# Two transformer layers on eight cores: accumulator copies ahead of norm work on VectorE, and casts, weight loads and adds at the stage borders in another order

## The diff under test

1. In attention, at the step where both fall, VectorE does `ep_copy` ahead of the unit work (`ahead`: norm maximum, evacuations).
2. The casts of `wd` in attention 0: five instead of eight beside the norm, the first at row block 11 instead of 3; afterwards one at every unit, 64 in all instead of 60. The late list in the expert stage falls from 12 casts to the 8 of `wu`, issued after the adds of groups 0 to 3, none ahead of the first add.
3. The first quarter of the shared weights is loaded at the end of attention 0, the second at row blocks 4, 7 and 10 of the output projection (before: all six between 3 and 14).
4. In the expert stage the second half's shared weights are issued quarter by quarter ahead of the adds of groups 6 and 7 (before: after both).
5. Layer 1's V weights are issued within the last expert, ahead of the last adds; VectorE evacuates the last group after the first row block's statistics instead of after two blocks of statistics and a normalise.
6. Buffers get other places in SBUF, so that these loads find theirs free.

```diff
@@ layout
-    k.xr = [V((80 + 4 * i) * KB, D, F32) for i in range(4)]
-    k.xh = [V((96 + 2 * i) * KB, D) for i in range(2)]
-    k.bvr = V(100 * KB, D, BF16, 1)
-    k.wv = [V(off * KB, DC * 512)... for off in (188, 102)]
+    k.xr = [V((88 + 4 * i) * KB, D, F32) for i in range(4)]
+    k.xh = [V((104 + 2 * i) * KB, D) for i in range(2)]
+    k.bvr = V(202 * KB, D, BF16, 1)
+    k.wv = [V(off * KB, DC * 512)... for off in (192, 80)]
...
-    k.slot = [V((160 + 8 * i) * KB, 4096) for i in range(5)] + [V(80 * KB, 4096)]
+    k.slot = [V(off * KB, 4096) for off in (192, 80, 160, 168, 128, 184)]
@@ a_first
     a_stats(k, v, l, 0)
+    a_normalise(k, v, l, 0)
     a_stats(k, v, l, 1)
-    a_normalise(k, v, l, 0)
@@ ab_dve
         j, kc = l * NP * 4 + g // 16 - 1, g % 16
+        if g >= 16 and kc == 2:
+            ep_copy(j)
         ahead(g)
-        if g >= 16:
-            if kc == 2:
-                ep_copy(j)
-            elif kc in (4, 6, 8):
-                ep_rest(j, (kc - 4) // 2)
+        if g >= 16 and kc in (4, 6, 8):
+            ep_rest(j, (kc - 4) // 2)
@@
+def values_weights(k, g, l):
+    for h in range(2):
+        g.dma_start(out=k.wv[h], in_=k.dram[f"wv{l}"][h]...).then_inc(k.wv_ld[h], 16)
+        if h == 0:
+            g.dma_start(out=k.bvr, in_=k.dram[f"bv{l}"]).then_inc(k.bv_ld, 16)
-EARLY_CASTS = [3, 5, 7, 9, 11, 13, 14, 15]
+EARLY_CASTS = [11, 12, 13, 14, 15]
@@ ab_gp
     if l == 0:
         g.wait_ge(k.xr_ld[1], 16)
-    for h in range(2):
-        ...
+        values_weights(k, g, l)
...
-        if l == 0 and un % 10 < 9 and un < NU - 1:
-            cast(len(EARLY_CASTS) + un - 5 - un // 10)
+        if l == 0 and un < NU:
+            cast(len(EARLY_CASTS) + un - 5)
...
+        if l == 0 and un == NU - 1:
+            g.wait_ge(k.rp_q, NU)
+            for kind in range(3):
+                m_shared(k, g, 0, 0, kind)
@@ c_gp
-            if c == 3: ... wsg[0]; c == 6: wsu[0]; c == 9: wsd[0]
-            if c == 12: ... wsg[1]; c == 13: wsu[1]; c == 14: wsd[1]
+            if c in (4, 7, 10):
+                m_shared(k, g, 0, 1, (c - 4) // 3)
@@
-LATE = [(ex, q, 1) for ex in (14, 15) for q in range(4)] + [(15, q, 2) for q in range(4)]
+LATE = [(ex, q, 1) for ex in (14, 15) for q in range(4)]
@@ m_dve
-    a_first(k, v, 1)
+    a_stats(k, v, 1, 0)
     evac(NG - 1)
+    a_normalise(k, v, 1, 0)
+    a_stats(k, v, 1, 1)
@@
+def m_shared(k, g, half, q, kind):
+    dst, src = ((k.wsg, "wsg"), (k.wsu, "wsu"), (k.wsd, "wsd"))[kind]
+    g.dma_start(out=dst[q], in_=k.dram[src][2 * half + q]).then_inc(k.sh_ld[q], 16)
@@ m_gp
-    late(0)
-    late(1)
     for gr in range(6):
         m_add(k, g, gr)
-        if 2 * gr + 3 < len(LATE):
-            late(2 * gr + 2)
-            late(2 * gr + 3)
+        if 2 * gr + 1 < len(LATE):
+            late(2 * gr)
+            late(2 * gr + 1)
...
     gather(0)
     gather(1)
-    m_add(k, g, 6)
-    m_add(k, g, 7)
     for q in range(2):
         g.wait_ge(k.dn_mm, 56 + 4 * (q + 1))
         for kind in range(3):
-            shared(1, q, kind)
+            m_shared(k, g, 1, q, kind)
+        m_add(k, g, 6 + q)
...
+    g.wait_ge(k.up_mm, BASE[group_of("e", E - 2)] + 16)
+    values_weights(k, g, 1)
     m_add(k, g, group_of("e", E - 1))
@@ m_sp
-    s.wait_ge(k.wd_cv, 16 * (4 * E - 4))
+    s.wait_ge(k.wd_cv, 16 * 4 * E)
```

More of the change, by code:

```diff
@@ L158, in layout @@
     k.xln = V(0, DC * T).rearrange("p (i t) -> p i t", i=DC)
-    k.xr = [V((80 + 4 * i) * KB, D, F32) for i in range(4)]
-    k.xh = [V((96 + 2 * i) * KB, D) for i in range(2)]
-    k.bvr = V(100 * KB, D, BF16, 1)
-    k.wv = [V(off * KB, DC * 512).rearrange("p (i d) -> p i d", i=DC) for off in (188, 102)]
+    k.xr = [V((88 + 4 * i) * KB, D, F32) for i in range(4)]
+    k.xh = [V((104 + 2 * i) * KB, D) for i in range(2)]
+    k.bvr = V(202 * KB, D, BF16, 1)
+    k.wv = [V(off * KB, DC * 512).rearrange("p (i d) -> p i d", i=DC) for off in (192, 80)]
     k.v = [V(32 * KB + c * 3 * KB, NP * 192) for c in range(TC)]
@@ L175, in layout @@
     k.sq = [V((164 + i) * KB, 512) for i in range(4)]
-    k.wqk = [V((172 + 4 * i) * KB, 2048).rearrange("p (i c) -> p i c", i=DC) for i in range(2)]
-    k.cos, k.sin = V(180 * KB, T), V(184 * KB, T)
+    k.wqk = [V(off * KB, 2048).rearrange("p (i c) -> p i c", i=DC) for off in (172, 184)]
+    k.cos, k.sin = V(176 * KB, T), V(180 * KB, T)
     k.nat = [V((144 + 4 * i) * KB, D, F32) for i in range(2)]
     k.sgo = [V((156 + 2 * i) * KB, D) for i in range(2)]
-    k.sgi = [V((180 + 4 * i) * KB, D, F32) for i in range(2)]
+    k.sgi = [V((176 + 4 * i) * KB, D, F32) for i in range(2)]
     k.wo = V(188 * KB, DC * D).rearrange("p (i d) -> p i d", i=DC)
-    k.cr = [V(off * KB, D, F32) for off in (172, 176, 32, 36)]
+    k.cr = [V(off * KB, D, F32) for off in (172, 184, 32, 36)]
     k.x1 = [V((48 + 4 * i) * KB, D, F32) for i in range(3)]
@@ L199, in layout @@
     k.tmsk, k.tdif = V(203 * KB + 512, 2 * E, F32), V(203 * KB + 768, 2 * E, F32)
-    k.wsg = [V((112 + 8 * i) * KB, 4096) for i in range(2)]
-    k.wsu = [V((128 + 8 * i) * KB, 4096) for i in range(2)]
-    k.wsd = [V((144 + 8 * i) * KB, 4096) for i in range(2)]
-    k.slot = [V((160 + 8 * i) * KB, 4096) for i in range(5)] + [V(80 * KB, 4096)]
+    k.wsg = [V(off * KB, 4096) for off in (176, 120)]
+    k.wsu = [V(off * KB, 4096) for off in (152, 136)]
+    k.wsd = [V(off * KB, 4096) for off in (144, 112)]
+    k.slot = [V(off * KB, 4096) for off in (192, 80, 160, 168, 128, 184)]
     k.wh = [V((88 + 8 * i) * KB, 4096) for i in range(NHALF)]
@@ L208, in layout @@
     k.s2p = [V(off * KB, n * D).rearrange("p (j c) -> p j c", j=n)
-             for off, n in ((180, 4), (40, 4), (32, 4), (48, 4), (56, 6), (76, 8), (102, 2))]
+             for off, n in ((176, 4), (40, 4), (32, 4), (48, 4), (56, 6), (76, 8), (102, 2))]
     k.s2 = [part[:, j, :] for part in k.s2p for j in range(part.shape[1])]
@@ L526, in ab_dve @@
         v.tensor_scalar(k.a2[:], k.a2[:], 1.0 / HID1, None, ALU.mult).then_inc(k.a2_v, 1)
-EARLY_CASTS = [3, 5, 7, 9, 11, 13, 14, 15]
+def values_weights(k, g, l):
+    for h in range(2):
+        g.dma_start(out=k.wv[h], in_=k.dram[f"wv{l}"][h].rearrange("p (i d) -> p i d", i=DC)).then_inc(
+            k.wv_ld[h], 16)
+        if h == 0:
+            g.dma_start(out=k.bvr, in_=k.dram[f"bv{l}"]).then_inc(k.bv_ld, 16)
+EARLY_CASTS = [11, 12, 13, 14, 15]
 def ab_gp(k, g, l):
@@ L1171, in late @@
         ex, q, kind = LATE[i]
[L1172 to L1177, removed]
+        g.dma_start(out=k.wuc[i], in_=k.dram["wu"][ex, q]).then_inc(k.wl_cv, 16)
     g.wait_ge(k.c_lgt, TC)
```

## What the kernel has to compute

```python
x = x + attn0(layernorm(x))      # 16 heads of 64, rotary on q and k, softmax over 2048 keys
x = x + moe0(layernorm(x))       # 16 experts 1024 -> 2048 -> 1024, each takes its 256 best tokens
x = x + attn1(layernorm(x))      # 16 heads of 64, no rotary
x = x + ffn1(layernorm(x))       # 1024 -> 4096 -> 1024, weights alpha * sign(w)

# moe0, per sequence
scores = softmax(h @ gate_w.T)                       # top 256 tokens of each expert
eo = (gelu(xt @ Wg[e].T) * (xt @ Wu[e].T)) @ Wd[e].T * topk_w
out = scatter_add(eo) + (gelu(h @ Wsg.T) * (h @ Wsu.T)) @ Wsd.T   # routed + shared
```

## Where the time went without the edit

| | |
|---|---|
| time, 3 runs | 3715.79 us median (3627.29 to 3771.05) |
| profiled execution, its own time | 3607.55 us |
| its span, slowest core | 3605.9 us (8 cores: 3582.4 to 3605.9) |
| granted TensorE clock, mean of a core | 0.938 to 0.942 |
| busy TensorE / ScalarE / VectorE / GpSimd | 85% / 43% / 41% / 26% |
| TensorE waits for `wu` and `wg` loads | 156.4 and 90.4 us |

### One profiled run, no edit

The page is one execution under the profiler, slowest core; times in us unless marked ns, Lnnn a source line. Parts: engine busy times, 40 slices in busy tenths (PEclk is TensorE's granted clock), DMA queues, the critical chain, the costliest instruction groups (busy, mean ns, idle before and its releaser), DMA issues.

```text
span 3605.9 us, 53000 instructions; the slowest of 8 cores (3582.4 to 3605.9 us)
## 1 busy us (share of the span) xinstructions
PE 3072.3 (85%) x18214; PEld 1604.9 (45%) x18214; DVE 1464.7 (41%) x1995; ACT 1545.3 (43%) x1837; POOL 949.8 (26%) x844
## 2 busy tenths in 40 slices
PE   5899999988975888888577768799999998899998
PEld 2322222235643666666444445442222222466665
DVE  3476677654870112111111111246677777601011
ACT  2488888962210111111001101138888887233332
POOL 2333333224011111111111111136555554511010
PEclk8999999999997899999788888899999999999999
DMA  9999876439997999999999998625444445931010
GB/s 165 118 123 117 106 106 106 82 96 234 146 120 142 199 195 201 190 193 199 199 200 197 203 202 202 167 82 160 144 132 149 138 136 144 278 129 48 24 48 24
DMA packets 107902, 526.98 MB, mean 146 GB/s; under 512 B 13824, under 2 KB 14208, under 8 KB 78464
## 3 DMA queue, kind: packets, MB, share of 16 engines
q0 software_dynamic: 40352, 277.96, 50.4%
q1 hardware_dynamic: 67296, 245.63, 21.0%
HBM read 675.65 MB, written 155.19 MB: 230 GB/s over the span
## 4 chain that ended last, share of the span: by engine, by line
PE 55%; DMA 27%; DVE 6%; DVEq 4%; issue 3%; ACT 2%; POOL 2%; another core or an unknown queue 1%; SPq 0%; ACTq 0%; POOLq 0%
DMA arena<-wu 16%; PE ps L318 11%; PE ps L967 9%; PE ps L1258 6%; PE ps L307 6%; PE ps L1244 6%; PE ps L283 5%; PE ps L983 4%; DMA xres<-arena 4%; PE ps L268 2%; ACT arena L385 2%; DMA arena<-x 2%; PE ps L768 2%; DVEq L472 2%; DMA arena<-wuc 2%
## 5 line engine op out<-in xcount | busy, mean ns | idle before, releaser
L385 ACT ACTIVATE arena<-ps,mneg 128x1024 bf16<-128x1024 f32 x1024 | 1093.7, 1118 | 147.3 <-PE ps L307 145.0
L967 PE MATMUL ps<-arena 128*128 128x256 bf16 x6144 | 789.1, 284 | 277.1 <-DMA arena<-wu 156.4
L967 PEld LDWEIGHTS ps<-arena 128*128 128x128 bf16 x6144 | 620.1, 102 | 468.8 <-issue 314.4
L1053 ACT ACTIVATE arena<-ps 128x256 bf16<-128x256 f32 x384 | 147.2, 383 | 1223.7 <-PE ps L967 1219.1
L318 PE MATMUL ps<-arena 128*128 128x512 bf16 x2048 | 604.9, 388 | 58.0 <-DVE arena L468 57.1
L1113 DVE TENSOR_TENSOR arena<-arena,ps 128x256 bf16<-128x256 bf16 x384 | 160.2, 418 | 1052.2 <-ACT arena L1053 1044.9
L307 PE MATMUL ps<-arena 64*128 64x512 bf16 x2048 | 402.0, 388 | 31.6 <-ACT arena L385 24.6
L983 PE MATMUL ps<-arena 128*128 128x512 bf16 x1536 | 415.8, 399 | 12.9 <-DVE arena L1113 9.7
L283 PE MATMUL ps<-arena 128*128 128x512 bf16 x1024 | 375.1, 382 | 5.9 <-DVE nm L441 5.9
L307 PEld LDWEIGHTS ps<-arena 64*128 64x128 bf16 x2048 | 103.1, 93 | 458.5 <-issue 458.5
L550 POOL TENSOR_TENSOR arena<-arena 128x512 bf16<-128x512 bf16 x128 | 136.9, 1069 | 575.0 <-DVE arena L425 352.7
(11 more groups left out here) (143 smaller groups left out, 2611.0 us busy)
## 6 DMA issues: line engine op xcount, KB each, us to landing
wdc<-wd POOLq DMA_DIRECT2D x64, 1024.0 KB, 18.8
arena<-wdc SPq DMA_DIRECT2D x64, 1024.0 KB
arena<-wg POOLq DMA_DIRECT2D x64, 1024.0 KB, 37.7
arena<-wu POOLq DMA_DIRECT2D x56, 1024.0 KB, 43.0
arena<-x SPq DMA_DIRECT2D x32, 512.0 KB, 8.4
xres<-arena POOLq DMA_DIRECT2D x32, 512.0 KB
arena<-xres SPq DMA_DIRECT2D x32, 512.0 KB, 7.7
arena<-w1t SPq DMA_DIRECT2D x32, 512.0 KB, 4.2
```

The costliest lines, as they stand in the source:

```text
L385: s.activation(k.p[n % 6], bank(k, 2 * (n % 2), 2), AF.Exp, bias=k.mneg[p % 2][:], scale=0.125).then_inc(k.ex, 1)
L967: mm = t.matmul(bank(k, n % 3)[:, ts(kind, 256)], w[:, ts((fs % 4) * 8 + i)], x, start=(i == 0), stop=(i == DC - 1))
L1053: s.activation(k.hh[n % 4], bank(k, n % 3)[:, 0:256], AF.Gelu).then_inc(k.gl, 1)
```

## A guess before measuring

Attention bound by exponentials and TensorE, experts by the weight stream, borders by late single transfers. Gains of 50 + 15 + 25 + 15 + 10 = 115 us gave about 3510 us; some 30 us added for spread: 3540 us, range 3475 to 3625.

## On the chip

New time over old: 0.9733, so faster.

The changed kernel took 3530.03 us (median of 4 runs, 3529.29 to 3532.01). The ratio to the kernel before is 0.9733, 95% interval 0.9709 to 0.9756: faster. In some executions of either kernel one die runs at a lower clock and the time is some per cent longer; the plain median of the kernel before, 3671.57 us over 4 runs, holds such ones, while the ratio and all that follows leave them out, so that its time to compare with is 3627 us.

The account below looks back on a forecast made before the run.

Parts of the forecast that it names:

- the upward spread of the first three times: Three times of the kernel before spread from 3627 up to 3771 us; some 30 us added to the forecast.
- The step that sized it, 50 us: Attention block starts: copy ahead of the norm maximum removes TensorE's 55 waits, 57.1 us in all; 50 us expected.
- The start, 15 us from fewer early casts: Kernel start: TensorE waits 39.5 us for normalised rows whose loads share DMA engines with four early casts; 15 us gain.
- The shared groups, 25 us from adds and gather: Shared groups: fewer casts around the adds, earlier gather; its 22.2 us wait goes, with stalls around it 25 us.
- The step on the second half's shared weights, 15 us: Expert stage: these loads no longer wait for two adds, shortening the longest wg wait, 37.3 us, by about 15 us.
- Layer 1's start, 10 us: Layer 1's start: the evacuation no longer sits behind two row loads, gaining 10 of 16.3 us.
- The strongest way to the other side: Casts on full DMA engines fall behind, shared weights land late, long waits recur; gain eaten, ending near 3740 us.

Follow-up runs that it names:

- second profiled execution: The changed kernel, unaltered, run again beside the kernel before on another chip: 3502.22 us, ratio 0.9738.
- first execution: Profiled execution of the changed kernel in its first set of runs, whose median was 3530.03 us, ratio 0.9733 to the kernel before.
- The first comparison: The whole change against the kernel before, first set of runs: 3530.03 us against 3627 us, ratio 0.9733.

## Afterwards

### Why the prediction was right, and where its steps missed

The prediction was 3540 us in a range of 3475 to 3625, and the kernel took 3530 us (ratio 0.9733 to the kernel before, interval 0.9709 to 0.9756). On another chip it took 3502 us, ratio 0.9738 (0.9674 to 0.9801).

That the time fell 10 us from the forecast is in part luck. The forecast was a sum of gains, 115 us, on a base of 3627, about 3510 us, and 30 us on top for the upward spread of the first three times. Nothing in the result answers to these 30 us: the time to compare with stayed the 3627 us of the base. The sum promised about 18 us more than the 97 that were gained, and the 30 us covered the gap.

**The main cause is the copy in attention.** The kernel before with VectorE's copy of the accumulators moved ahead of the norm maximum, and nothing else, had the ratio 0.9804 (0.9756 to 0.9853). Its two attention stages took 59.5 us less, mean of the cores, out of 98.9 us that the whole change saved in its second profiled execution, where the two attention stages took 57.9 us less. Changing everything but this left both stages as they were (612.5 and 619.1 us against 612.3 and 619.0). The mechanism is the predicted one: TensorE's wait for the copy fell from 57.1 us in 55 waits to 3.4 in 7.

**The step that sized it, 50 us, was too small.** It took the 57.1 us of TensorE's waits and took something off. ScalarE's idle time before its exponentials fell by 60.0 us, from 145.0 to 85.0, and the stages by as much. In attention this idle time is the better price, since it also holds what follows a wait: in the one block start read ahead, TensorE waited 0.99 us and ScalarE stood still for 1.23:

```profile
338.44 1.11 ACT L385 ACTIVATE arena<-ps,mneg 128x1024 bf16<-128x1024 f32 x1 [1.23 <-PE ps L307]
```

**The start, 15 us from fewer early casts, was sized too high.** The first scores came 6.3 to 11.2 us earlier in the runs with the changed casts (138.0 to 142.9 against 149.2). TensorE's wait for normalised rows didn't shrink on every core (39.5 us before on the core shown, 46.1 after). The traces show why: VectorE's long wait for a row load moved. Before, it stood at row block 8, between the casts; in the changed kernel it stands at the last row block, behind the casts that now start at row block 11 (before, then changed):

```profile
73.44 1.29 DVE L393 BATCH_NORM_STATS2 stt<-arena 128x6 f32<-128x512 f32 x2 [17.52 <-DMA arena<-x]
```

```profile
120.65 1.29 DVE L393 BATCH_NORM_STATS2 stt<-arena 128x6 f32<-128x512 f32 x2 [22.54 <-DMA arena<-x]
```

Every run with the changed casts also has VectorE's new order at the first row block, and no run separates the two.

**The shared groups, 25 us from adds and gather, came out as predicted, and 8.9 us more that stood in no term.** Groups 2 to 7 took 24.2 us less (178.8 to 154.6), and TensorE's wait for the gather, 22.0 us as the mean of the cores, went. The late casts are half of it: put back, they brought 12.4 us and 10.2 us of this wait, and the first add took 49.3 us to land instead of 24.2. What shortened the other half was not separated. Groups 0 and 1 took 8.9 us less (50.7 to 41.8). These come from loading the second quarter of the shared weights earlier in the output projection: loaded at its end again, they held the last row stores, VectorE waited 7.8 us for these, and the two groups took 49.9 us.

**The step on the second half's shared weights, 15 us, failed.** Putting the adds ahead of these loads again cost only 5.4 us in expert 0 (106.6 against 101.2). The step said that the loads no longer wait for two adds. True, but GpSimd's wait of 22 us for an add to land didn't go away: it moved between the shared weights and expert 0's last gate weights, which are now issued 30.8 us after its first product instead of 12.6. TensorE's longest wait for gate weights, 37.3 us before, became 32.1.

**Layer 1's start, 10 us, was right at the place and wrong in the sum.** TensorE's wait of 16.3 us for the last evacuation went, and the first transposes came 10.4 to 10.7 us sooner after the experts' end. VectorE's new order alone isn't worth that: with V's weights loaded after the last add again, as in the kernel before, the transposes came only 4.8 us sooner. But V's weights, loaded within the last expert, lengthened it and the shared group behind it from 71.0 to 78.9 us together. The whole border gained 2.8 us, and with the V weights loaded late it gained the same (91.4 against 91.0 us).

**What was left out: the casts behind attention 0.** "The strongest way to the other side", casts that fall behind, did happen on a small scale. The casts landed 62.5 us after issue at the median in the changed kernel's first execution and 18.8 before; with only the copy moved it was 28.2, and with the new casts but the copy as before 47.1. With attention 0 shorter by the copy, the queue was still full when the output projection began. Row loads took 20.4 us there instead of 6.3, and the stage took 119.2 us instead of 111.8 with four casts fewer at the end of attention 0 (they were left to the shared groups). That is 7 us, more than half of what keeping late casts out of the shared groups brought, and it is a cost that the copy alone and the reordered casts alone don't have. In the first execution attention 0 also lost 8 us more than in the second, and a new wait of 9.3 us for the q and k weights stands beside it on the core shown; the second has none.

So the sum held because its terms missed to both sides. Against the second execution (saved: 57.9 us in attention, 33.1 in the shared groups, 6.3 at the start, 6.5 in expert 0, 2.8 at layer 1's start) 8 us each were too little for attention and the shared groups, and 9, 9 and 7 too much for the other three; 7 were given back in the output projection and 1 in the experts behind. That makes 98.9 of the predicted 115 us. The first comparison gives 97 (2.67% of 3627). The shared groups' 8 us too few are the effect in groups 0 and 1 that no term held.

### What to carry to other kernels

Where one engine releases a buffer and does other work at the same step, put the release first, and price the gain by the idle time of the engine that sets the pace: here 60 us of ScalarE's for the exchange of two VectorE operations of 1.22 and 0.69 us. For transfers issued in one program order, write down which later transfer inherits the wait when one is moved ahead. A stage made faster meets the next stage's transfers earlier, so the queue's state at the border must be looked at again after each gain.

### What the runs showed of the hardware that was not expected

- Four casts of 2 MB read and 1 MB written decided whether the DMA engines were full when attention 0 ended: their share was 0.97 against 0.10 in the 27 us ahead of the projection's first product, and 1.01 against 0.74 in the 35 us behind it. Attention 0 itself gave no sign of this: it took 583.5 us with 60 casts and 584.8 with 64.
- The same expert code differed by 1.3 to 1.5% between sets of runs in the stretch paced by weights (1028.8 us in the first, 1014.1 to 1015.8 in the later ones), with the granted clock at 0.94 to 0.95 in all of them. A difference of 10 us in such a stretch says nothing when the executions come from different sets.
